# State-space inputs: the first batch between the steps of the matrix exponential, and another order of the batches

### What does this kernel compute?

```python
x_norm = _layernorm(_layernorm(x), ln_in_g, ln_in_b)          # 8 batches x 512 tokens x 256
xc = conv(x_norm over tokens, conv_w, 3 taps, per channel) + conv_b
x_norm = x_norm + xc
gate_all = x_norm @ gate_w.T + gate_b                         # 256 -> 512
gate, input_gate = gate_all[..., :H], gate_all[..., H:]
gate = sigmoid(gate)
Bm = x_norm * sigmoid(input_gate) @ B_w.T + B_b               # 256 -> 64
Cm = x_norm @ C_w.T + C_b                                     # 256 -> 64
A_bar = expm(dt_A * A)                                        # 64 x 64
# a later block: layer_norm(ctx_1024, g1, b1), 8 x 1024 x 256
```

### What does the change do?

The steps of the exponential become functions, and VectorE's statistics, norms and convolution of batch 0, the statistics of context 0 and those of batch 1 are set between them. `x` of batch 0 is loaded first. First norms now run two batches ahead of their use, and two sets of norm buffers take the place of one. The context is loaded two batches ahead into a double buffer. Padding (`xpad` from `tp`) goes from VectorE to ScalarE. The turned context `nf` shares the memory of `n_low`, so ScalarE waits for the store of the low part. All four parts of a context are turned within its batch. The C and B projections come at the end of the same batch, C in the PSUM buffer of the input gate. GpSimd's subtraction waits for chosen VectorE operations, and the low part of the weights is made in two halves.

```diff
-        raw = pool_.sb("raw", [P, CT, D])
+        raw = pool_.sb("raw", [P, 2, CT, D])
-        nf = pool_.sb("nf", [P, 2, KD, T])
+        c_ps = ig_ps[:, 0, 0:NT * S].rearrange("p (j s) -> p j s", j=NT)
+        nf = n_low[:, :, :, :].bitcast(F32)
...
# TensorE
+                for n in range(STEPS - 2):
+                    expm_step(n)
+                turn(0)
+                for n in range(STEPS - 2, STEPS):
+                    expm_step(n)
+                for b in range(B):
...
                     pe.wait_ge(conv_done, 6 * b + 6)
+                        pe.wait_ge(c_done, b)
+                    input_gate(b, 0)
+                        turn_context(b, 0, 0)
+                    input_gate(b, 1)
...
+                    if b + 1 < B:
+                        turn(b + 1)
+                    turn_context(b, 0, 1)
+                        pe.wait_ge(gpre_done, b)
+                    output_gate(b, (0, 1))
+                    turn_context(b, 1, 0)
+                    output_gate(b, (2, 3))
+                    turn_context(b, 1, 1)
+                    if b + 1 < B:
+                        project_c(b)
+                        project_b(b)
...
# ScalarE
+                def pad(b):
+                    act.wait_ge(xT_ready, b + 1)
+                    if b:
+                        act.wait_ge(conv_done, 6 * b)
+                    for c in range(KD):
+                        act.activation(xpad[:, c, 1:T + 1], tp[:, c, :], ACT.Identity, bias=col("ln_in_b", c),
+                                       scale=col("ln_in_g", c)).then_inc(xpad_done, 1)
                 def keep_turned(b, r, c):
                     if c == 0 and b:
-                            act.wait_ge(n_low_done, 2 * (b - 1) + r + 1)
+                        act.wait_ge(low_stored[r], 16 * b)
...
+                pad(0)
+                norm_context(0)
+                for b in range(B):
+                    gate_input(b, 0)
+                    if b:
+                        keep_turned(b, 0, 0)
+                    gate_input(b, 1)
...
+                    if b + 1 < B:
+                        pad(b + 1)
+                    keep_turned(b, 0, 1)
                     split_high(b, 0)
+                    keep_turned(b, 1, 0)
+                    keep_turned(b, 1, 1)
+                    split_high(b, 1)
                     if b < W_STAGES:
                         weights_high(b)
+                    if b + 1 < B:
+                        norm_context(b + 1)
+                    gate_output(b)
...
# GpSimd
+                for b in range(B):
+                    if b + 2 < B:
+                        pool.wait_ge(first.normed, NT * (b + 3))
                     if b:
                         split_low(b - 1, 1)
+                    if b + 2 < B:
+                        second.on_gpsimd(pool, b + 2, g)
+                    if 0 < b <= W_STAGES:
+                        weights_low(b - 1, 1)
                     if b + 1 < B:
                         shift_of(b + 1)
+                        pool.wait_ge(conv_done, 6 * b + 12)
                     split_low(b, 0)
+                    if b + 3 < B:
+                        first.on_gpsimd(pool, b + 3, g)
                     if b < W_STAGES:
+                        weights_low(b, 0)
                 split_low(B - 1, 1)
...
# VectorE
+                first.some_stats(dve, x_of(0), (0, 1))
+                expm_step(0)
+                first.some_stats(dve, x_of(0), (2, 3))
+                expm_step(1)
+                first.aggregate(dve, 0)
+                expm_step(2)
...
+                expm_step(15)
+                convolve(0)
+                for n in range(16, STEPS):
+                    expm_step(n)
+                first_norm(1)
+                second_moments(1)
+                first_moments(2)
+                transition()
+                for b in range(B):
+                    if b + 1 < B:
+                        second_norm(b + 1)
+                    if b == 0:
+                        biases()
+                    else:
                         keep_b(b - 1)
+                    if b + 2 < B:
+                        first_norm(b + 2)
+                        second_moments(b + 2)
+                    if b + 1 < B:
+                        context_moments(b + 1)
                     dve.wait_ge(sig_done, 2 * b + 2)
+                    dve.tensor_tensor(sig[:, :, :], sig[:, :, :], x2[:, b % 2, :, :], ALU.mult).then_inc(xg_done, 1)
+                    if b + 1 < B:
+                        convolve(b + 1)
+                    dve.wait_ge(gt_ready, 2 * b + 2)
...
+                    if b + 3 < B:
+                        first_moments(b + 3)
+                    keep_c(b)
                 keep_b(B - 1)
```

More of the change, by code:

```diff
@@ L83, in __init__, with some_stats, aggregate @@
             nc, semctx, tag + "_ln", "stats_done mv_done eps_added rstd_done normed")
+    def some_stats(self, dve, src, tiles):
+        for j in tiles:
+            dve.bn_stats(self.stats[:, j, :], src(j)).then_inc(self.stats_done, 1)
     def moments(self, dve, n, src):
-        for j in range(self.tiles):
-            dve.bn_stats(self.stats[:, j, :], src(j)).then_inc(self.stats_done, 1)
+        self.some_stats(dve, src, range(self.tiles))
+        self.aggregate(dve, n)
+    def aggregate(self, dve, n):
         dve.wait_ge(self.stats_done, n * (self.tiles + 1) + self.tiles)
@@ L215, in ssm_inputs @@
         cnorm = NormBuffers(nc, ctx, semctx, "sic", CT)
-        norm = NormBuffers(nc, ctx, semctx, "si")
+        first = NormBuffers(nc, ctx, semctx, "si1")
+        second = NormBuffers(nc, ctx, semctx, "si2")
         tp = pool_.ps("tp", [P, KD, T])
@@ L234, in ssm_inputs @@
         W_STAGES = 5
+        STEPS = EXPM_TERMS + EXPM_HALVINGS
         def weight_stage(i, part):
@@ L272, in store_weights, with store_high, store_low @@
                                          w.xv[:, part, i - 2, T:2 * T].bitcast(F32)).then_inc(w_stored, 16)
[L274 to L278, removed]
+                def store_high(b, r):
                     sp.wait_ge(n_high_done, 2 * b + r + 1)
-                    sp.dma_start(io["norm_t"][b][:, :, cols], n_high[:, r, :, :].bitcast(F32)).then_inc(high_stored[r], 16)
+                    sp.dma_start(io["norm_t"][b][:, :, r * T:(r + 1) * T],
+                                 n_high[:, r, :, :].bitcast(F32)).then_inc(high_stored[r], 16)
+                def store_low(b, r):
                     sp.wait_ge(n_low_done, 2 * b + r + 1)
[L282 to L290, removed]
+                    sp.dma_start(io["ctx_low"][b][:, :, r * T:(r + 1) * T],
+                                 n_low[:, r, :, :].bitcast(F32)).then_inc(low_stored[r], 16)
                 def store_b(b):
@@ L317, in _ @@
             def _(pe):
[L318 to L335, removed]
                 def turn(b):
-                    pe.wait_ge(norm.normed, 8 * b + 8)
+                    pe.wait_ge(second.normed, NT * (b + 1))
                     if b:
@@ L345, in turn, with expm_step, offset @@
                     last.then_inc(xT_ready, 1)
+                def expm_step(n):
+                    pe.wait_ge(step, n + 1)
+                    if n < EXPM_TERMS:
+                        pe.matmul(em[:, 0:S], m_pair[:, 1, :], t_pair[:, 0, :], start=True, stop=True)
+                        pe.matmul(em[:, S:2 * S], m_pair[:, 0, :], t_pair[:, 1, :], start=True,
+                                  stop=True).then_inc(mm, 1)
+                    else:
+                        pe.matmul(em[:, 0:S], t_pair[:, 1, :], t_pair[:, 0, :], start=True, stop=True)
+                        pe.matmul(em[:, S:2 * S], t_pair[:, 0, :], t_pair[:, 1, :], start=True,
+                                  stop=True).then_inc(mm, 1)
+                def offset():
+                    pe.wait_ge(step, STEPS + 1)
+                    pe.matmul(off, stb_wide[:, :], t_pair[:, 0, :], start=True, stop=True).then_inc(mm, 1)
                 def turn_context(b, r, c):
@@ L353, in turn_context, with input_gate, output_gate, project_c @@
                     last.then_inc(turned, 1)
+                def input_gate(b, m):
+                    for k in range(KD):
+                        last = pe.matmul(ig_ps[:, m, :], gate_w[:, k, D + m * P:D + (m + 1) * P], x2[:, b % 2, k, :],
+                                         start=(k == 0), stop=(k == KD - 1))
+                    last.then_inc(ig_ready, 1)
+                def output_gate(b, tiles):
+                    for j in tiles:
+                        for k in range(KD):
+                            last = pe.matmul(gt_ps[:, j, :], x2[:, b % 2, k, j * P:(j + 1) * P], gate_w[:, k, 0:D],
+                                             start=(k == 0), stop=(k == KD - 1))
+                    last.then_inc(gt_ready, 1)
+                def project_c(b):
+                    pe.wait_ge(sig_done, 2 * b + 2)
+                    for j in range(NT):
+                        for k in range(KD):
```

(148 more changed lines are left out.)

222 lines of the change are left out of this document (91 added, 131 removed).

### What did one profiled run look like?

How to read it: one execution, slowest core, us unless ns; L and a number is a source line. 1 busy time by engine, 2 the same in 40 slices (tenths; PEclk the granted TensorE clock), 3 DMA queues, 4 the chain that set the end, 5 groups by cost and what they waited for, 6 DMA issues and landing times. The chain is left out here.

```text
span 5451.5 us, 70001 instructions
## 1 busy us (share of the span) xinstructions
PE 4905.0 (90%) x23486; PEld 2622.3 (48%) x23500; DVE 3718.7 (68%) x6776; ACT 2832.5 (52%) x6097; POOL 2455.9 (45%) x1424
## 2 busy tenths in 40 slices
PE   5699998589999898789969999999999999999955
PEld 3455555334444365444445555555555555555423
DVE  6666666578888676477656766666666666666588
ACT  2477775167777533366734445444544444454423
POOL 3455554300000011100028777877787777777700
PEclk8799999789999999799989999999999999999977
DMA  4467777624433101734373334333333433333200
GB/s 142 153 244 245 251 245 242 188 68 74 76 67 73 26 0 68 225 75 78 60 235 81 85 93 96 82 86 93 90 86 85 97 87 86 87 97 84 49 35 20
DMA packets 342963, 593.52 MB, mean 109 GB/s; under 512 B 38576, under 2 KB 131824, under 8 KB 341600
## 3 DMA queue, kind: packets, MB, share of 16 engines
q1 hardware_dynamic: 340448, 585.06, 39.9%
q10 hardware_dynamic: 2176, 4.19, 0.2%
HBM read 333.70 MB, written 221.25 MB: 102 GB/s over the span
## 5 line engine op out<-in xcount | busy, mean ns | idle before, releaser
L2423 POOL TENSOR_TENSOR la_acc<-la_acc,la_pr 128x1024 f32<-128x1024 f32 x704 | 1696.6, 2410 | 496.7 <-ACT la_pr L2381 461.4
L2381 ACT ACTIVATE la_pr<-la_s_ps 128x512 f32<-128x512 f32 x1536 | 793.4, 603 | 973.4 <-PE la_s_ps L2233 972.1
L2240 PE MATMUL la_o_ps<-la_pr,la_vf 128*64 128x512 f32 x3072 | 743.8, 605 | 0.0
L2232 PE MATMUL la_s_ps<-la_q_hl,la_k_hh 128*128 128x512 f32 x1536 | 691.8, 450 | 1.8 <-ACT la_q_hs L2357 1.3
L1641 DVE TENSOR_REDUCE ca_mx<-ca_m_ps 128x2 f32<-128x1024 f32 x512 | 600.8, 1217 | 132.8 <-PE ca_m_ps L1503 132.7
L1604 ACT ACTIVATE ca_pr<-ca_s_ps 128x512 f32<-128x512 f32 x1024 | 541.7, 601 | 255.4 <-PE ca_s_ps L1510 252.2
L2450 DVE TENSOR_REDUCE la_mx<-la_m_ps 128x2 f32<-128x1024 f32 x384 | 462.9, 1205 | 215.6 <-PE la_m_ps L2215 207.1
L2233 PE MATMUL la_s_ps<-la_q_hs,la_k_l 65*128 65x512 f32 x1536 | 608.9, 396 | 0.0
L2450 DVE TENSOR_REDUCE la_mx<-la_misc 128x2 f32<-128x1024 f32 x384 | 466.1, 1214 | 0.0
L107 POOL TENSOR_TENSOR ff_ln_var_eps<-ff_ln_mv,g_eps 128x4 f32<-128x4 f32 x32 | 6.7, 208 | 951.7 <-DVE ff_ln_mv L92 951.7
L2232 PEld LDWEIGHTS la_s_ps<-la_q_hl,la_k_hh 128*128 128x128 f32 x1536 | 290.0, 189 | 243.5 <-ACT la_pr L2381 103.5
(11 more groups left out here) (359 smaller groups left out, 8316.7 us busy)
## 6 DMA issues: line engine op xcount, KB each, us to landing
la_k_hh<-scratch_k_high SPq DMA_DIRECT2D x128, 512.0 KB, 6.6
scratch_k_high<-sc_k_high SPq DMA_DIRECT2D x128, 256.0 KB, 2.6
scratch_k_low<-sc_k_low SPq DMA_DIRECT2D x128, 256.0 KB, 2.8
la_w_parts<-scratch_w_parts SPq DMA_DIRECT2D x64, 512.0 KB, 6.2
la_k_l<-scratch_k_low SPq DMA_DIRECT2D x64, 512.0 KB, 8.4
la_vf<-scratch_xv SPq DMA_DIRECT2D x64, 512.0 KB, 4.1
ca_ks<-scratch_k_rows SPq DMA_DIRECT2D x128, 192.0 KB, 6.3
scratch_vaug<-sc_v SPq DMA_DIRECT2D x16, 1024.0 KB, 4.4
```

What stands on the lines that cost most here:

```text
L2232: pe.matmul(s_ps[:, bank, :], k_hh[:, par, h, keys], q_hl[:, par, h, :], start=True, stop=False)
L2240: last = pe.matmul(o_ps[XD * h:XD * h + XD, :], vf[:, par, st, XD * h:XD * h + XD], pr[:, st % LAG, h, :], start=(st == 0), stop=(st == XT ...
L2381: act.activation(pr[:, st % LAG, h, :], s_ps[:, (2 * st + h) % 3, :], ACT.Exp, scale=scale).then_inc(p_done, 1)
L2423: pool.tensor_tensor(total, total, exps, ALU.add).then_inc(acc_done, 1)
```

### How fast was the old version?

| | |
|---|---|
| median of 3 runs | 5449.23 us (5446.93 to 5465.97) |
| profiled execution, time and span | 5453.24 us, 5451.5 us |
| mean granted TensorE clock of it | 0.953 |
| TensorE, VectorE, ScalarE, GpSimd busy | 90%, 68%, 52%, 45% of the span |
| this stage: first DMA issue, last DMA issue | 6.62 us, 250.84 us |
| first instruction of the scan | 255.07 us |

### What was predicted before the run?

It took VectorE as the fullest engine, with hand-overs no engine fills; start 17, six periods 25 and tail 5 us gave about 47, taken as 43 for the store wait: 5406 us, range 5388 to 5430.

### Did it help?

New time over old: 0.9869, so faster.

The kernel after takes 5382.5 us (median of 4 runs, 5377.14 to 5387.63), the one before 5450.15 us beside it; the ratio is 0.9869, 95% interval 0.9857 to 0.9881. The profiled execution of after took 5385.85 us. That is 67.6 us faster, where 43 were forecast.

What follows compares the result with a forecast made beforehand.

Steps and rivals of the forecast that it cites:

- norms a batch ahead: In the periods: with the sigmoid freed from the B projection, a reason for a period near VectorE's own time; no separate size.
- The period: Between gate outputs: 24.7 us falls to 20.5, near VectorE's 18.3 without padding plus gaps and collisions; six periods gain 25 us.
- the largest hand-over: ScalarE's sigmoid of the input gate, held 48.6 us in total by the B projection of the batch before.
- The start: First batch's work fills VectorE's 0.8 us pauses in the exponential, stretching it about 5 us; first gate matmul gains 17 us.
- The end: Tail of the stage: it loses the late half of the context, a gain of 5 us.
- The wait for the store: ScalarE writes the turned context into the buffer the low part's store must have left; 43 us taken instead of about 47.
- the case feared most: ScalarE waits each batch for two subtractions and two stores, one behind a load: period 31.3 us, kernel 29 us later, 5478.

### Why was the prediction wrong?

**The main cause of the gain.** After the change VectorE, which does the most work in this stage, hardly waits any more. In the six periods from the second to the eighth input gate it paused for 26.3 of 150.7 us before and for 5.4 of 100.5 us after, and it was busy for 124.4 us before and 95.1 after.

Of the 26.3 us, 19.1 stood in front of the second norm, until GpSimd had computed its factor `rstd` behind the low part of a weight, and in the one period without such a weight that wait was 1.25 instead of 3.6 us and the period 22.6 instead of 25.0 to 25.8, with as many VectorE operations. After the change `rstd` is ready when VectorE needs it, and this wait is gone; that is read from the traces, for no run put it back alone.

The norms of the next batches, which now stand ahead of the product of the input gate, also keep VectorE busy until the sigmoid comes: with the second norm put back behind the product, and the first norm and statistics that follow, VectorE waited 20.0 us for the sigmoid, its pauses were 24.1 us again, and the kernel took 5407.5 us, 0.9921 of before instead of 0.9869, about 28 (17 to 39) of the 71 us that 0.9869 is worth. The prediction gave norms a batch ahead as one of its reasons, without a price.

**The period was mis-sized; this is the step that failed.** The prediction took VectorE's busy time, 19.9 us a period, subtracted 1.6 us of padding and added 2.2 us for gaps: 20.5 us, six periods with 4.2 us gained in each. Measured are 16.8 us where VectorE has a full batch's work, 100.5 us for six periods, 50.2 us gained instead of 25. That VectorE's own time would be the period was right; both numbers around it were wrong. Six periods of 20.5 us would be 123.0; of the 22.5 us too many, 14.7 lie in the busy time (six times 18.3 against 95.1) and 7.8 in the gaps (six times 2.2 against 5.4, of which 0.2 in a full period and 3.0 in one long one).

The reason for the larger part is that the busy time of before held waiting that the profile counts as work. In every batch one of the second norm's four operations took about 2.36 us, as long as the GpSimd subtraction of 2.35 us beside it, and the others 0.40 each. Over the six periods the 24 operations of that norm took 20.0 us before and 11.4 after, the six products 13.5 and 7.2, with the same shapes. The Trainium skill, "SBUF — State Buffer", section "SBUF: two separate sides", describes a port pair that VectorE and GpSimd hold exclusively, for a whole instruction; the trace agrees, with that norm's four operations at 3.33 us beside the subtraction and at 1.38 us without one. With GpSimd's two waits taken out, which only choose the moment of its subtractions, the first norm doubled from 516 to 1051 ns, VectorE was busy for 104.9 instead of 95.1 us, and the six periods took 5.8 us more; the kernel took 5395.7 us, about 13 more by the ratios, just beyond the noise, of which its profiled run shows 4.8 up to the scan. The rest of the fall in busy time is the padding (9.2 us) and some 5 us of norms and statistics that now lie ahead of these six periods, in a longer first one.

**The B projection.** Before, the projection of a batch to B ran behind the next batch's input gate, and the sigmoid of that gate waited for it. The prediction named this wait of ScalarE, 48.6 us in all, as the largest hand-over. It was not the limit of before: VectorE waited only 2.0 us for the sigmoid over the six periods. In the new order it does count: with the projection put back behind the next input gate the kernel after took 5401.0 us, about 21 (10 to 32) us of the gain by the ratios, of which its profiled run, its quickest, showed 8.0 up to the scan; the rest isn't traced.

**TensorE's clock did not matter before.** The input gates took 5.2 to 6.6 us (0.55 granted in the last one) where one at the full clock takes 3.8. Extra matmuls in TensorE's waits of the kernel before raised the granted clock from 0.81 to 0.93 and shortened the input gate to 3.7 us, and the time stayed: ratio 1.0003, interval 0.9993 to 1.0012, which leaves room for 4 us; the one profiled run with them reached the scan 5.5 us sooner. The Trainium skill, "TensorE: Matmul & The Clock Gate", Part 1, ties the clock to how busy the engine has been; the trace agrees, with 0.50 granted behind a wait of 3.7 us. So in the kernel before the clock followed from the waits and was not the limit.

**The start was over-sized.** The first batch's work was to go into VectorE's pauses in the matrix exponential. 17 us were forecast for this, with 5 us more for the exponential and nothing lost in the first period. The exponential took 7.8 us more (27.1 instead of 19.3). The first input gate came 13.6 us earlier, but the first period grew from 18.5 to 26.4 us, because the transition, the biases and the work for later batches moved into it; at the second input gate 5.7 us were left. The interleaving is still worth some 7 to 11 us by the trace: with the exponential in one piece that gate came 10.8 us later and the scan 6.8; the kernel took 5397.4 us, 10 more by the ratios, within their noise. The setup was seen and priced at nothing.

**The end was under-sized.** From the last input gate to the scan it took 33.1 us before and 19.3 after, 13.7 us gained where 5 were forecast. The last input gate ran at 0.55 of the clock before and at 1.00 after, and all four parts of the context were turned before the last C projection ended, where the second half followed the last B projection before. No run took this term apart, so these reasons are not shown.

**The wait for the store.** ScalarE now writes the turned context into the buffer that the store of the low part must have left; 4 us were taken off for this, and the case feared most had a wait of two subtractions, two stores and a load in every batch and a period of 31.3 us. The profiled run has three waits of 1.33, 4.20 and 0.95 us; only the second made a long period, 21.2 instead of 16.8 us, with TensorE at half the clock behind it. The 4 us agree with that one period, but no row led to them, so this is luck. The feared case also took its stores at 153 GB/s, the mean of a stretch in which the DMA engines were busy for 0.47 of the time; after the change 323 GB/s moved at a share of 1.00, where a 512 KB store is 1.6 instead of 3.4 us by estimate.

In sum 5.7 + 50.2 + 13.7 = 69.6 us in the stage, 67.6 in the time, where 17 + 25 + 5 less 4 were forecast. The periods and the end gave 34 us more than that, the start 11 less. The padding's share isn't settled: with it back on VectorE a full period was 18.3 us long, but the kernel at 5387.9 us could not be told from the one after. The shares of the parts need not add up, since each was taken out alone.

### What carries over to other kernels?

When a stage is bound by one engine with pauses, look for work of a later batch that can stand ahead of each wait; here 21 us of pauses went from six periods. Before busy time is taken as a floor, compare an operation's mean with its shortest time for the same shape: here 890 against 399 ns, and the surplus was waiting for another engine, which went down when that engine's work was moved. A slow clock and a long wait of another engine were worth little here, since the engine that closes the loop hardly waited for them.

### What did the runs show of the hardware?

A norm on VectorE that ran beside GpSimd's 2.35 us subtraction finished only when that had ended: 3.32 us for four operations in the kernel with extra matmuls, just as before it, and 1.38 us for the same four when no subtraction was running (47.21 us in after). One operation takes the whole delay, 2.37 us at most in before where the median is 0.40, and the profile shows it as busy time. The statistics don't lengthen: in after, where 30 of the 48 of the context in the six periods run beside a GpSimd subtraction (of the context or of a weight), they take 407 ns each, as against 411 before, where none does.
